# Eight cores, a 2048x2048 block with two feed-forward branches: output pieces turned by transposing transfers, first weights loaded earlier

**Profiler page.** The page is one execution under the profiler, slowest core; times in us unless marked ns, Lnnn a source line. Parts: engine busy times, 40 slices in busy tenths (PEclk is TensorE's granted clock), DMA queues, the critical chain, the costliest instruction groups (busy, mean ns, idle before and its releaser), DMA issues.

```text
span 2518.6 us, 35233 instructions; the slowest of 8 cores (2501.1 to 2518.6 us)
## 1 busy us (share of the span) xinstructions
PE 2417.1 (96%) x12280; PEld 1123.8 (45%) x12280; DVE 1314.1 (52%) x2095; ACT 550.4 (22%) x783; POOL 198.6 (8%) x344
## 2 busy tenths in 40 slices
PE   5999999999998989999999999988999999999998
PEld 3544444444443434444444444433444444444444
DVE  6510144435567844655655554564465555465466
ACT  4512233311113323013013013101301301301300
POOL 0000000000000010010001100000010000100000
PEclk9999999999999999999999999989999999999999
DMA  8530133233221464445544554777755555555587
GB/s 216 138 64 1 26 66 60 52 93 80 34 51 43 121 130 84 84 86 94 90 84 84 88 93 88 179 169 176 146 85 89 89 90 84 86 89 92 86 182 203
DMA packets 118554, 245.19 MB, mean 97 GB/s; under 512 B 12777, under 2 KB 55785, under 8 KB 115826
## 3 DMA queue, kind: packets, MB, share of 16 engines
q0 software_dynamic: 61472, 162.59, 39.8%
q1 hardware_dynamic: 56914, 80.35, 10.3%
HBM read 376.07 MB, written 29.40 MB: 161 GB/s over the span
## 4 chain that ended last, share of the span: by engine, by line
PE 90%; DMA 5%; DVE 2%; issue 1%; ACT 0%; SPq 0%; DVEq 0%; ACTq 0%; POOLq 0%
PE pt_a L1077 46%; PE pt_b L1077 12%; PE pt_a L796 8%; PE pt_a L953 4%; PE pt_b L953 4%; PE pt_b L937 4%; DMA bufA<-x 3%; PE pt_a L976 2%; PE pt_b L976 2%; PE pt_a L910 1%; DMA pool<-in_w_p 1%; DMA pool<-x 1%; PE pt_a L824 1%; PE pt_b L871 1%; PE pt_a L912 1%
## 5 line engine op out<-in xcount | busy, mean ns | idle before, releaser
L1369 DVE TENSOR_TENSOR bufA<-pt_a,bufA 128x512 bf16<-128x512 f32 (+1 forms) x480 | 331.8, 692 | 443.8 <-PE pt_a L1077 443.0
L1077 PE MATMUL pt_a<-bufB,pool 128*128 128x512 bf16 x2248 | 511.2, 381 | 7.8 <-DVE bufA L1343 6.4
L1077 PE MATMUL pt_a<-pool 128*128 128x512 bf16 x1536 | 349.3, 380 | 3.7 <-DVE bufA L1369 3.7
L1077 PEld LDWEIGHTS pt_a<-bufB,pool 128*128 128x128 bf16 x2248 | 220.6, 98 | 274.5 <-issue 15.4
L1552 ACT ACTIVATE bufA<-pt_a 128x512 f32<-128x512 f32 x160 | 95.5, 597 | 856.6 <-PE pt_a L1077 856.6
L1077 PE MATMUL pt_a<-bufB,bufA 128*128 128x512 bf16 x1080 | 247.3, 381 | 1.4 <-DVE bufA L1369 1.4
L796 PE MATMUL pt_a<-bufA,pool 128*128 128x512 bf16 x1024 | 229.9, 385 | 2.8 <-DVE pool L1184 2.8
L1077 PEld LDWEIGHTS pt_a<-pool 128*128 128x128 bf16 x1536 | 149.8, 98 | 182.4 <-issue 6.1
L1555 ACT ACTIVATE pool<-bufA,b_c 128x512 bf16<-128x512 f32 x192 | 138.5, 722 | 315.8 <-DVE bufA L1369 315.8
L1369 DVE TENSOR_TENSOR bufA<-pt_b,bufA 128x512 bf16<-128x512 f32 (+1 forms) x160 | 110.7, 692 | 148.3 <-PE pt_b L1077 147.9
L1077 PE MATMUL pt_a<-pool,bufA 128*128 128x512 bf16 x768 | 175.1, 381 | 3.2 <-DVE bufA L1369 3.1
(11 more groups left out here) (190 smaller groups left out, 2286.6 us busy)
## 6 DMA issues: line engine op xcount, KB each, us to landing
pool<-w_p POOLq DMA_DIRECT2D x172, 512.0 KB, 7.1
bufA<-w_p POOLq DMA_DIRECT2D x84, 512.0 KB, 7.2
pool<-x SPq DMA_DIRECT2D x16, 1024.0 KB, 9.4
pool<-in_w_p POOLq DMA_DIRECT2D x16, 512.0 KB, 7.0
pool<-out_w_p POOLq DMA_DIRECT2D x16, 512.0 KB, 5.1
bufA<-x SPq DMA_DIRECT2D x32, 256.0 KB, 5.1
out<-bufA SPq DMA_DIRECT2D x32, 256.0 KB, 3.9
bufB<-x SPq DMA_DIRECT2D x32, 256.0 KB, 11.8
```

The lines of the kernel that those rows point to most:

```text
L1077: i = e.matmul(bank(u, x), wblk(u, b)[:, k * 128:(k + 1) * 128], X_(name, k) if up else H_(name, k), start=(k == 0 and j in (0, 1, 3)), st ...
L1369: e.tensor_tensor(out, bank(u, x), other, ALU.add).then_inc(s["v_rd"], 1)
```

**Starting point.**

- time, median of 3 runs: 2517.02 us (2513.52 to 2639.46)
- profiled execution: 2520.16 us, slowest core's span 2518.6 us
- spans of the cores: 2501.1 to 2518.6 us, granted clock 0.987 to 0.992
- PE busy: 2417.1 us (96%)
- DVE busy: 1314.1 us (52%)
- ACT busy: 550.4 us (22%)
- queue of SP, packets and bytes: 56914, 80.35 MB
- queue of GpSimd, packets and bytes: 61472, 162.59 MB

**Reference program.**

```python
x = layernorm(x)                                  # 8 items of 2048 tokens x 2048
h = layernorm(xn) @ in_w                          # 16 heads of 128
y = scan over the tokens with A, Bm, Cm, Dm @ out_w
x1 = xn + y
m  = gelu(layernorm(x1) @ w1 + b1) @ w2 + b2      # hidden 8192
moe = sum over 8 experts of combine[:, e] * (xn @ Wa[e] @ Wb[e])
out = x + (x1 + m) + moe
```

**Patch.** The weights of units 0 and 1 are issued between Wb's tiles instead of after the last. The first group's 32 pieces go over units 58 to 75, one a unit and then two. The pieces 0 to 55 are turned by `dma_start_transpose` on SP into SBUF, two at a time (four transfers of 128x256) in the first group, eight at a time (four transfers of 128x1024) in the second; x has three buffers there instead of four. The last eight pieces are turned by TensorE as before, but are cut by block of the last tiles, and five of them lie inside the last unit. The residual comes back in four parts as the pieces are done.

```diff
-    for g in range(2):
-        i = u - 64 * g - 58
-        if 0 <= i < 8 and u < NU:
-            return [32 * g + 4 * i + n for n in range(4)]
-    return []
+    if 58 <= u < 62:
+        return {4: u - 58}
+    if 62 <= u < 76:
+        return {1: 2 * u - 120, 4: 2 * u - 119}
+    if 122 <= u < 126:
+        return {j: 4 * u - 456 + n for n, j in enumerate((1, 2, 4, 5))}
+    if u == 126:
+        return {j: 47 + j for j in range(1, 6)}
+    if u == 127:
+        return {0: 53, 1: 54, 2: 55, 3: 56, 4: 57}
+    return {}
...
     def turned(n):
+        if n >= 62:
+            return pt[0][:, (n - 62) * 512:(n - 61) * 512]
...
-            return strip((7, 13, 14, 15)[n % 4]).bitcast(F32)
+            return strip((7, 13, 14)[n % 3]).bitcast(F32)
         return bufB[:, (n % 16) * D:(n % 16) * D + 1024].bitcast(F32)
 
...
+        if n < 32:
+            return strip(15)[:, n % 2 * 512:n % 2 * 512 + 512]
+        c = n % 16 * D + 1024
+        return bufB[:, c:c + 512]
+
+    def tbs(n, j, num):
+
+        if n < 32:
+            return bass.AP(bufA, 15 * D + 1024 + j * 128, [[NT * D, 128], [512, num], [1, 128]])
+        return bass.AP(bufB, n % 16 * D + 1024 + j * 128, [[NT * D, 128], [D, num], [1, 128]])
...
+        return ((0, 0), (0, 2), (1, 4), (1, 6), (0, 4), (0, 6), (1, 0), (1, 2))[n - 56]
+
     def piece(t, n):
 
+        if n >= 56:
+            i, t0 = last_piece(n)
+            return bass.AP(t, (1024 + t0 * 128) * D + i * 1024 + 768,
+                           [[D, 128], [128 * D, 2], [1, 256]])
...
+        def turn(n, num):
+
...
+            if n % 8 == 0:
+                e.wait_ge(s["v_rd"], reads_before(pair_end(n) + 1))
+            if 2 <= n < 32:
+                e.wait_ge(s["v_f"], n)
+            elif n >= 48:
+                e.wait_ge(s["v_f"], n - 8)
+            p0, t = n % 32 // 8 * 2, n % 8
+            for j, m in enumerate((p0, p0 + 1, p0 + 8, p0 + 9)):
+                e.dma_start_transpose(out=tbs(n, j, num), in_=A(m, t * 128, (t + num) * 128)
+                                      ).then_inc(s["tr0" if n < 32 else "tr1"], 16)
+
+        turn(0, 2)
         for n in range(32):
             e.wait_ge(s["v_f"], n + 1)
-            e.dma_start(out=piece(d_out_t, n), in_=two(xo(n))).then_inc(s[f"qo{n % 4}"], 16)
-            if 2 <= n < 30:
-                e.wait_ge(s[f"qo{(n - 2) % 4}"], 16 * ((n - 2) // 4 + 1))
+            e.dma_start(out=piece(d_out_t, n), in_=two(xo(n))).then_inc(s[f"qo{n % 3}"], 16)
+            if n % 2 and n < 31:
+                turn(n + 1, 2)
+            if 1 <= n < 30:
+                e.wait_ge(s[f"qo{(n - 1) % 3}"], 16 * ((n - 1) // 3 + 1))
                 e.dma_start(out=two(xo(n + 2)), in_=piece(d_x_t, n + 2)).then_inc(
-                    s[f"gx{(n + 2) % 4}"], 16)
-        for j in range(4):
-            e.wait_ge(s[f"rp{j}"], 64)
-        for j in range(4):
-            e.dma_start(out=bass.AP(bufA, 4 * j * D, [[NT * D, 128], [D, 4], [1, 1024]]),
-                        in_=d_r1p[:, 4 * j:4 * j + 4]).then_inc(s[f"rr{j}"], 16)
+                    s[f"gx{(n + 2) % 3}"], 16)
+            if n == 7:
+                for j in range(4):
+                    e.wait_ge(s[f"rp{j}"], 64)
+            if n % 8 == 7:
+                for m in (n // 8 * 2, n // 8 * 2 + 8):
+                    e.dma_start(out=bass.AP(bufA, m * D, [[NT * D, 128], [D, 2], [1, 1024]]),
+                                in_=d_r1p[:, m:m + 2]).then_inc(s[f"rr{n // 8}"], 16)
         e.wait_ge(s["p_p"], 7 * 120)
         for n in range(16):
             e.dma_start(out=two(xo(32 + n)), in_=piece(d_x_t, 32 + n)).then_inc(s[f"hx{n}"], 16)
+        turn(32, 8)
...
+            if n in (7, 15):
+                turn(33 + n, 8)
...
+            if m in (6, 8, 10, 12):
+                u, half = ((0, 0), (0, 1), (1, 0), (1, 1))[m // 2 - 3]
+                if m == 6:
+                    e.wait_ge(s["p_st"], 4)
+                    e.wait_ge(s["v_mb"], 4)
+                e.dma_start(out=wraw(u, half), in_=wsrc(u, half)).then_inc(s[f"wl{u}"], 16)
+
+        for u in range(2, NU):
...
+                e.wait_ge(s["v_rd"], reads_before(NU - 1) + (2, 5, 6, 7)[(n - 56) // 2])
+            if 58 <= n < 62:
                 e.wait_ge(s["v_f"], n - 1)
-            p0, t = n % 32 // 8 * 2, n % 8
-            for j, m in enumerate((p0, p0 + 1, p0 + 8, p0 + 9)):
-                i = e.matmul(turned(n)[:, j * 128:(j + 1) * 128], A(m, t * 128, t * 128 + 128),
+            for j in range(4):
+                t = t0 + j // 2
+                i = e.matmul(turned(n)[:, j * 128:(j + 1) * 128],
+                             A(6 + 8 * h + j % 2, t * 128, t * 128 + 128),
                              ident_b[:, :], start=True, stop=True)
             i.then_inc(s["p_f"], 1)
...
+                    if u == NU - 1 and j == 5 and k == 5:
+                        turn(58)
+                        turn(59)
+                    if u == NU - 1 and j == 6 and k == 7:
+                        turn(60)
...
-        for n in range(56, 64):
+                if u == NU - 1 and j in (3, 4):
+                    turn(53 + j)
+        for n in range(61, 64):
...
-            e.wait_ge(s["p_f"], n + 1)
+            if n < 56:
+                e.wait_ge(s["tr0" if n < 32 else "tr1"], 64 * (n // 2 + 1 if n < 32 else n // 8 - 3))
+            else:
+                e.wait_ge(s["p_f"], n - 55)
             if n < 32:
-                e.wait_ge(s[f"gx{n % 4}"], 16 * (n // 4 + 1))
...
+            e.tensor_tensor(xo(n), tb(n) if n < 56 else turned(n), xo(n), ALU.add
+                            ).then_inc(s["v_f"], 1)
...
+                if 1 in turns:
                     finish(turns[1])
-                wsum(u + 1, 2)
-                wsum(u + 1, 3)
+                for j in range(4):
+                    wsum(u + 1, j)
...
+            if 72 <= u < 80 and p % 2 == 0:
+                e.wait_ge(s[f"rr{p // 2}"], 32)
             read(0, R_(0, 0, p), 0, R_(0, 0, p))
             wsum(u + 1, 0)
+            if 0 in turns:
+                finish(turns[0])
             e.wait_ge(s["v_rd"], n_rd + 1)
             read(1, R_(0, 0, p), 1, R_(0, 0, p))
             wsum(u + 1, 1)
-            if turns:
-                finish(turns[0])
+            if 1 in turns:
+                finish(turns[1])
             read(2, R_(0, 1, p), 0, R_(0, 1, p))
             wsum(u + 1, 2)
-            if turns:
...
-        for n in range(56, 64):
+        for n in range(60, 64):
             finish(n)
```

More of the change, by code:

```diff
@@ L542, in xo, with tb, last_piece @@
         if n < 32:
-            return strip((7, 13, 14, 15)[n % 4]).bitcast(F32)
+            return strip((7, 13, 14)[n % 3]).bitcast(F32)
         return bufB[:, (n % 16) * D:(n % 16) * D + 1024].bitcast(F32)
+    def tb(n):
+        if n < 32:
[6 more added lines that the diff above has]
+        return bass.AP(bufB, n % 16 * D + 1024 + j * 128, [[NT * D, 128], [D, num], [1, 128]])
+    def last_piece(n):
+        return ((0, 0), (0, 2), (1, 4), (1, 6), (0, 4), (0, 6), (1, 0), (1, 2))[n - 56]
     def piece(t, n):
+        if n >= 56:
+            i, t0 = last_piece(n)
+            return bass.AP(t, (1024 + t0 * 128) * D + i * 1024 + 768,
+                           [[D, 128], [128 * D, 2], [1, 256]])
         row = n // 32 * 1024 + n % 8 * 128
@@ L635, in sync @@
             park_r(i)
-        for i, n in ((14, 0), (11, 1), (13, 2), (15, 3)):
+        for i, n in ((14, 0), (11, 1), (13, 2)):
             e.wait_ge(s[f"rp{i % 4}"], 16 * (i // 4 + 1))
@@ L644, in sync @@
                             in_=d_x1p[:, m:m + 4]).then_inc(s[f"xr{b}"], 16)
+        e.wait_ge(s["rp3"], 64)
+        def turn(n, num):
[10 more added lines that the diff above has]
+        turn(0, 2)
         for n in range(32):
             e.wait_ge(s["v_f"], n + 1)
-            e.dma_start(out=piece(d_out_t, n), in_=two(xo(n))).then_inc(s[f"qo{n % 4}"], 16)
-            if 2 <= n < 30:
-                e.wait_ge(s[f"qo{(n - 2) % 4}"], 16 * ((n - 2) // 4 + 1))
-                e.dma_start(out=two(xo(n + 2)), in_=piece(d_x_t, n + 2)).then_inc(
-                    s[f"gx{(n + 2) % 4}"], 16)
-        for j in range(4):
-            e.wait_ge(s[f"rp{j}"], 64)
-        for j in range(4):
-            e.dma_start(out=bass.AP(bufA, 4 * j * D, [[NT * D, 128], [D, 4], [1, 1024]]),
-                        in_=d_r1p[:, 4 * j:4 * j + 4]).then_inc(s[f"rr{j}"], 16)
+            e.dma_start(out=piece(d_out_t, n), in_=two(xo(n))).then_inc(s[f"qo{n % 3}"], 16)
[3 more added lines that the diff above has]
+                e.wait_ge(s[f"qo{(n - 1) % 3}"], 16 * ((n - 1) // 3 + 1))
+                e.dma_start(out=two(xo(n + 2)), in_=piece(d_x_t, n + 2)).then_inc(
+                    s[f"gx{(n + 2) % 3}"], 16)
[6 more added lines that the diff above has]
+                                in_=d_r1p[:, m:m + 2]).then_inc(s[f"rr{n // 8}"], 16)
         e.wait_ge(s["p_p"], 7 * 120)
@@ L667, in sync @@
                     s[f"hx{(n + 14) % 16}"], 16)
```

(87 more changed lines are left out.)

**After the run.**

| | before | after |
|---|---|---|
| lowest run | 2513.52 us | 2577.97 us |
| profiled execution | 2520.16 us | 2577.97 us |
| slowest core's span | 2518.6 us | 2576.4 us |
| PE busy | 2417.1 us (96%) | 2422.4 us (94%) |
| DVE busy | 1314.1 us | 1312.5 us |

The kernel became slower: the interval lies wholly above 1, though it does not settle whether by more than 2%.

The account below looks back on a forecast made before the run. The prediction took TensorE, busy 96% of the span, to bound the kernel where the change acts. Its terms, -12 -16 -12 -3 +18 = -25 us, gave 2492 us, range 2455 to 2560.

Parts of the forecast that it names:

- The way it called the strongest to the other side: Transposing transfers several times slower, filling engines the weights need; second group loses three times 35 us, about 2590 us; slower: 0.17.
- First weights between Wb's tiles: Hand-over from Wb to the units: weights loaded between Wb's tiles arrive in time, ending VectorE's and TensorE's waits, about -12 us.
- First group, 16 of 24 us regained: Spread over 18 units, loads have twice the time; of 24 us of stops and lower clock, 16 come back.
- lower clock: First group before the change: products of eight matmuls run slower behind each stop, costing about 5 us more.
- Turning taken off TensorE: Turning of 56 pieces at 0.22 us each leaves TensorE, all of it on the chain, -12 us.
- Second group, three stops of 4 us and half again: Second group: TensorE loses 4 us three times waiting for transfers, as much as half again at lower clock, +18 us.
- the 8 to 10 us for four transfers: Second group: estimated time for four 256 KB transfers in a row, against 6.9 us for which TensorE can go on.
- The end: Behind the last product, ten us: with five pieces done inside the last unit some 3 us go.

**Why the prediction missed.**

Main cause: the pieces turned by transfers are asked for only after VectorE has freed their buffer, and it comes for the next ones 6 to 9 us later in the first group, while the round (the add that frees the buffer, a store's issue and four more on SP's queue, the landing) takes about 13 us; in the second group it comes 2 to 5 us after they can be asked for, and they take 9 to 17 us. VectorE stands at the add that wants the piece (76.7 us in the first group, 32.9 us in the second), and TensorE behind it (53.3 and 31.6 us). With the same pieces turned by TensorE and all else of the change kept, the span was 104.5 us shorter (2471.9 against 2576.4 us).

The prediction was 2492 us, within 2455 to 2560; the profiled run took 2577.97 us and no run took less. The way it called the strongest to the other side, about 2590 us, came near in time, but by luck: it put three times 35 us into the second group (with them in place of the +18 the sum is 2579), where TensorE waited 31.6 us in all, and nothing into the first, which lost the most. It needed transfers several times slower than plain ones; they took twice as long to issue and 1.7 times as long to land. And it had the weights held up; VectorE waited 0.6 us for weights in the second group.

- *First weights between Wb's tiles, -12 us.* Measured: the stretch up to unit 56 is 9.4 us shorter, 8.3 us of it behind the start of Wb (at 775.4 us before, 774.3 us after). TensorE's 6.4 us in front of the first unit and the slow matmuls behind them went. The 7.1 us wait inside Wb stood unchanged in every kernel: it has nothing to do with the first units' weights, though it waits for the same line of VectorE. Two waits at different places had been read as one stop.
- *First group, 16 of 24 us regained.* This is the step that failed. What the spread could regain was even put too low: with TensorE turning all pieces the stretch fell from 816.6 to 781.6 us, 35 us, which are all of TensorE's waits there (19.6 us in the units' matmuls, 3.9 us in the turning ones) and some 12 us of lower clock (TensorE busy 793.1 against 780.8 us for the same matmuls), which the prediction put at 5. With the transfers it rose to 853.5. The prediction counted the 64 transfers as sharing SP's queue and put at nothing what VectorE must wait for: there are two pieces' worth of buffer, so a pair can be asked for only when the last one is added. Adding up the round from the trace of the kernel before would have shown that a stop was due, though not its size: an add of 0.7 us, a store's issue and four more of about 0.6 us each and a landing of 3.9 us are an estimated 7.6 us, against the 6 us of half a unit; measured were 13. Giving the pieces twice the buffer, at the cost of one x buffer, took VectorE's wait for them to 2.4 us; the loss went over to x (72.2 us of VectorE's waits) and only 25.4 us were regained. No run had enough buffers for both.
- *Turning taken off TensorE, -12 us.* 0.22 us a piece is right, and 12 us is all that there was to gain. The transfers cost 104.5 us more than they gained. 70 to 80 of them are the wait; 25 to 35 remained when TensorE turned the pieces and the transfers ran with nobody waiting for their data. In that kernel VectorE waited 48.6 us for x in the first group, against 0.9 us without the transfers, and a store took 6.0 us to land against 4.3 (medians, 1640 to 1800).
- *Second group, three stops of 4 us and half again, +18 us.* The place and the number of the stops were right, the size was not: TensorE's waits there came to 31.6 us, and the granted clock of the stretch fell from 0.97 to 0.87. The term mis-sized is the 8 to 10 us for four transfers: from the moment they were allowed they took 17.3, 15.7 and 8.7 us, of which issuing them was 11.4, 11.2 and 6.3 us, and TensorE waited 12.8, 12.9 and 5.9 us. The DMA engines were 93 to 98% busy around the three. With plain copies in the transfers' place the first two stops of VectorE were still 13.2 and 11.8 us, and with half of the x loads moved behind the first transfers the first stop fell from 12.9 to 9.0 us only. Compared with TensorE turning the pieces the stretch was 33.3 us longer.
- *The end, -3 us.* 4.2 us: 10.4 us behind the last product became 6.2.

In sum, by stretch and with the 12 us of turning shared out by pieces (7 and 5 us), the prediction had -12 for the first stretch, -23 for the first group and +10 for the second with the end. Measured: -9.4, +36.9 and +30.3, 57.8 us slower. Of the 83 us between them 60 lie in the first group. The Trainium skill, page "VectorE: DVE Perf Modes", section "Rules for kernel authors", advises TensorE for a 128x128 transpose where a PSUM destination is fine and the crossbar otherwise; by this rule the trace agrees, 0.22 us for four blocks on TensorE against a round of 13 us.

Open: why the issue of one 256 KB transfer took 1.3 us in some places and 6.4 us in others was not isolated. The engines' load does not separate them: they were 98, 97 and 93% busy around the issues that took 11.4, 11.2 and 6.3 us for four. Plain copies showed the same spread (0.6 to 5.0 us), and with the transfers running for nobody the first four took 24.2 us to issue.

**What to carry to other kernels.**

A gain on the bounding engine is worth its row, 12 us here; before giving the work to a DMA queue, write down the round from the event that frees the buffer to the instruction that waits for the data (issues in a row, landing under load) and set it against the distance in the program. If the round is longer, more buffers must come with it, and they must not come from another ring that is as tight. Read the good parts of a mixed change one by one: the spread over more units, the early weights and the cut tail together, with TensorE turning all pieces, made this kernel 1.8% faster.

**What the runs showed of the hardware.**

- A 128x256 bf16 transposing transfer from SBUF to SBUF was issued in 1.2 us and a plain copy of the same bytes in 0.6 us; over all 76 transfers, 64 of this size and 12 of 256 KB, the median landing was 6.1 against 3.6 us. The Trainium skill, page "Advanced Engine Details and Errata", section "X-Bar Transpose (TRN2)", says that transposing DMAs on trn2 are as fast as regular ones. Between these sizes and under this load they were not, and the measurement decides; large transfers by themselves were not tried.
- DMA issues, 1610 to 1740 (median us from issue to landing), with TensorE turning all pieces: x loads took 4.2 us without transposing transfers and 6.2 us with them running for nobody. The kernel before, which packs 27 x loads into the same time and has no transfers, took 6.3 us, so more plain transfers in the same time go with the same delay:

```profile
bufA<-x SPq DMA_DIRECT2D x16, 256.0 KB, 4.2
```

```profile
bufA<-x SPq DMA_DIRECT2D x14, 256.0 KB, 6.2
...
bufA<-bufA SPq DMA_TRANSPOSE x34, 7.3
```

- Short stops cost TensorE more than their length here. In the first group's stretch of the changed kernel the waits were 53.3 us, but it was 71.9 us longer than with TensorE turning all pieces, which there spends 7 us on the turning besides, and after a stop of some 5 us eight matmuls took 3.2 to 3.6 us, at the 1.2 GHz level, instead of 1.73 us at 2.4 GHz; the granted clock of the stretch was 0.97 against 1.00.
